# Loading the first head's value rows into another buffer, and making its third quarter of values right behind the first

## The edit

The rows of head 0 go to the buffer `ev` (unused until the first block is copied out) in place of spare room in `rhs`. The first two quarters are loaded as soon as SyncE has issued its last x tile, the third when the last degree pass is done. The third quarter of the values is made ahead of `sem_inc(s.bank_free, 2)` and of the masks of q = 2 to 5; before, it was made after them.

```diff
-        seq0 = spare[:, seq0_at:prod0_at].rearrange("p (t d) -> p t d", d=DH)
+        ev_all = ev.rearrange("p k b c -> p (k b c)")
+        seq0 = [ev_all[:, at:at + CT * DH].rearrange("p (t d) -> p t d", d=DH)
+                for at in (1056, 1056 + CT * DH, 0, CT * DH)]
...
-                sp.dma_start(seq0[:, c * CT:(c + 1) * CT, :], seq_ld[0, c, :, :, :]).then_inc(seq0_loaded[c], DMA)
-
-            sp.wait_ge(s.proj_written, 2 * NT)
-            for c in range(NB - 1):
+                sp.dma_start(seq0[c], seq_ld[0, c, :, :, :]).then_inc(seq0_loaded[c], DMA)
+
+            for c in range(2):
                 load_seq0(c)
+            sp.wait_ge(s.degree_made, NT)
+            load_seq0(2)
...
-                rows, cols = seq0[:, ts, :], colB[:, 0, ts, :]
+                rows, cols = seq0[c], colB[:, 0, ts, :]
...
-                    nc.vector.tensor_tensor(prod0[:, :, 0:DH], seq0[:, ts, :],
+                    nc.vector.tensor_tensor(prod0[:, :, 0:DH], seq0[c],
...
             first_values(0, 0, 0)
+            first_values(2, 7, 2)
             nc.vector.sem_inc(s.bank_free, 2)
...
             make_pos(first[2])
             make_neg(first[2])
-            first_values(2, 7, 2)
             make_pos(first[3])
```

## What the kernel has to compute

```python
seq = (x @ W_seq).reshape(N, H, DH)                  # N 4096, H 16, DH 64
score1 = jnp.einsum('nhd,d->hn', seq, a1)
score2 = jnp.einsum('nhd,d->hn', seq, a2)
scores = leaky_relu(score1[:, :, None] + score2[:, None, :], 0.2)
scores = scores + (1.0 - adj)[None, :, :] * MASK_VAL
attn = jax.nn.softmax(scores, axis=-1)
hidden = jnp.einsum('hij,jhd->ihd', attn, seq).reshape(N, D_IN)
hidden = elu(hidden @ W_out + b_out)
return layernorm(x + hidden)
```

## The kernel as it stood

| | us |
|---|---|
| time, median of 3 (lowest, highest) | 2634.68 (2633.24, 2636.03) |
| profiled execution, its span | 2635.82, 2633.6 |
| TensorE busy | 2591.9 (98%) |
| VectorE busy | 2341.8 (89%) |
| ScalarE busy | 2090.9 (79%) |
| last x tile's load issued | 367.30 |
| last two adjacency loads issued | 381.45 and 382.99 |
| last degree pass of ScalarE ends | 404.60 |
| first three loads of head 0's rows issued, from | 408.73 |
| VectorE makes the first quarter of values | 418.71 to 422.95 |
| VectorE makes the third quarter of values | 432.62 to 439.80 |
| GpSimd makes the second and fourth quarter | 422.87 to 440.79 |
| ScalarE makes the nine early compares of block 1 | 451.62 to 461.08 |
| TensorE's first product of block 1 | 462.80 |

### Profiler output for the unedited kernel

The page is one execution under the profiler, slowest core; times in us unless marked ns, Lnnn a source line. Parts: engine busy times, 40 slices in busy tenths (PEclk is TensorE's granted clock), DMA queues, the critical chain, the costliest instruction groups (busy, mean ns, idle before and its releaser), DMA issues.

```text
span 2633.6 us, 85944 instructions
## 1 busy us (share of the span) xinstructions
PE 2591.9 (98%) x36620; PEld 2224.1 (84%) x36620; DVE 2341.8 (89%) x3435; ACT 2090.9 (79%) x2006; POOL 134.6 (5%) x141
## 2 busy tenths in 40 slices
PE   8999997999999999999999999999999999999998
PEld 4555556999999999999999999999999999944443
DVE  6787678999999999999999999999999998766666
ACT  5656569999999999999999999999999999622222
POOL 3342002000000000000000000000000000000000
PEclk9999998999999999999999999999999999999999
DMA  8787672111111121112111211111121111456554
GB/s 243 221 210 188 167 172 69 33 33 36 38 40 33 37 44 34 33 37 44 33 37 34 44 32 37 39 39 33 37 45 32 35 31 37 116 148 157 150 149 130
DMA packets 319517, 204.58 MB, mean 78 GB/s; under 512 B 280848, under 2 KB 281360, under 8 KB 315280
## 3 DMA queue, kind: packets, MB, share of 16 engines
q1 hardware_dynamic: 298512, 127.21, 20.5%
q0 software_dynamic: 7040, 41.95, 7.5%
q10 hardware_dynamic: 13824, 33.56, 3.3%
HBM read 164.13 MB, written 55.31 MB: 83 GB/s over the span
## 4 chain that ended last, share of the span: by engine, by line
PE 74%; issue 16%; DMA 6%; ACT 1%; DVE 1%; POOL 1%; ACTq 0%; POOLq 0%; SPq 0%; DVEq 0%
PE ps L1056 70%; DMA adj_in<-in_adj 6%; PE ps L969 1%; PE ps L970 1%; PE ps L971 1%; POOL adj_odd L358 1%; ACT adj_in L458 0%; POOL rstd L439 0%; ACT state L541 0%; PE ps L959 0%; ACT seq_o L475 0%; PE ps L987 0%; ACT adjT L468 0%; ACTq L478 0%; DMA hid_d<-vbuf 0%
## 5 line engine op out<-in xcount | busy, mean ns | idle before, releaser
L511 ACT ACTIVATE state<-s1row,s 128x1024 int8<-128x1024 f32 x1512 | 1593.6, 1141 | 36.9 <-PE ps L1056 36.9
L1056 PE MATMUL ps<-rhs,state 128*128 128x130 f16 x16384 | 1221.5, 220 | 9.0 <-DVE state L719 5.7
L1056 PE MATMUL ps<-rhs,neg 128*128 128x130 f16 x16384 | 1222.4, 220 | 0.0
L1056 PEld LDWEIGHTS ps<-rhs,state 128*128 128x128 fp8e4 x16384 | 1005.0, 97 | 9.7 <-issue 9.4
L1056 PEld LDWEIGHTS ps<-rhs,neg 128*128 128x128 fp8e4 x16384 | 1004.5, 97 | 0.0
L719 DVE SCALAR_TENSOR_TENSOR state<-state,adjT 128x1024 uint32<-128x1024 uint32 x512 | 626.3, 1223 | 27.8 <-ACT state L511 16.3
L708 DVE TENSOR_SCALAR state<-s1row,s 128x1024 uint8<-128x1024 f32 x504 | 376.7, 747 | 0.0
L727 DVE TENSOR_SCALAR neg<-state 128x2048 uint16<-128x2048 uint16 x512 | 352.9, 689 | 9.5
L536 ACT ACTIVATE ev<-ps 128x1040 f32<-128x1040 f32 x128 | 133.0, 1039 | 85.3 <-PE ps L1056 85.2
L969 PE MATMUL ps<-w_hi,xT_hi 128*128 128x512 f16 x496 | 188.7, 380 | 8.3 <-DVE xT_lo L626 8.2
L970 PE MATMUL ps<-o_w,hT_hi 128*128 128x512 f16 x512 | 194.0, 379 | 0.0
(11 more groups left out here) (106 smaller groups left out, 1753.4 us busy)
## 6 DMA issues: line engine op xcount, KB each, us to landing
s1row<-s_d SPq DMA_DIRECT2D x63, 512.0 KB, 4.3
xin<-in_x SPq DMA_DIRECT2D x32, 512.0 KB, 6.9
adj_in<-in_adj POOLq DMA_DIRECT2D x16, 1024.0 KB, 13.9
adj_odd<-in_adj POOLq DMA_DIRECT2D x16, 1024.0 KB, 9.7
seq_d<-seq_o ACTq DMA_DIRECT2D x64, 256.0 KB, 7.1
hid_d<-vbuf SPq DMA_DIRECT2D x128, 128.0 KB, 2.6
xres<-in_x SPq DMA_DIRECT2D x32, 512.0 KB, 4.9
out<-ybuf ACTq DMA_DIRECT2D x32, 512.0 KB, 4.9
```

The costliest lines, as they stand in the source:

```text
L511: nc.scalar.activation(state[:, slot, jj, :].bitcast(I8), s1row[:, slot_row, :], ACT.Sign, scale=-1.0, bias=ns2[:, head, j:j + 1]).then_in ...
L1056: return nc.tensor.matmul(ps[:, k, br * V2:(br + 1) * V2], m[:, sl, jj, k * P:(k + 1) * P].bitcast(F8), rhs[:, par, j, br, :], start=start ...
```

## Timing with the edit

Run time stayed within half a per cent, up by 0.13%.

| | before | changed |
|---|---|---|
| time, median of 20, us | 2636.65 | 2639.62 |
| lowest, highest | 2632.67, 2640.90 | 2637.54, 2645.06 |
| profiled execution, its span | 2635.82, 2633.6 | 2638.68, 2636.6 |
| ratio (95% interval) | | 1.0013 (1.0008 to 1.0019) |

What follows compares the result with a forecast made beforehand. TensorE, held up by VectorE, was taken to set the time. The 8.2 us less T won in block 0 is hardly kept; block 1 0 to 2.2 us later and up to 2.6 of half clock gave plus 1.5: 2636.2 us, range 2632 to 2640.

Steps and rivals of the forecast that it cites:

- the path: Block 0 into block 1: late bank release delays TensorE, then ScalarE's compare of q = 8 and copy-out, then block 1.
- its sum: Whole kernel: plus 1.5 us, between minus 1 and plus 4.8.
- What can be won: TensorE in block 0: 5.66 us gap before q = 6 and some 2.6 us of half clock, together 8.2 us.
- The moved work holds up the release: Start of block 0: moved values stand ahead of the bank release, so TensorE starts later by their whole length T.
- It takes long because GpSimd works beside it: VectorE's third quarter: 7.2 us beside GpSimd, 4.2 for the first quarter without it; new place contended, T 5 to 7.2.
- The earlier loads free nothing: Loads of head 0's rows: they fall in a quiet stretch before 381 us and free nothing that waits.
- ScalarE's wait and block 1's delay: ScalarE's compare of q = 8 needs q = 0 done; block 1 starts 0 to 2.2 us later, TensorE idles about 3.
- The half clock behind the new gap: TensorE behind the idle gap ahead of block 1: may bring a second half-clock stretch, up to 2.6 us more.
- the low end given to the moved work's length: VectorE's moved third quarter: T of 5 us, at which q = 0 ends at 433.9 and block 1 starts 0 us later.
- The forecast's way to a slower result: T 7.2 or more and clock falling in the new gap: 2.2 + 2.6 us plus later ScalarE catching-up, 2640.5 us.
- The weight of 0.87 on a change within 0.2%: Whole kernel's time: chance 0.87 within 0.2%, 0.05 faster by over 0.2%, 0.08 slower by over 0.2%.

## Looking back

### Why the forecast had the path right and its sum too low

Times here are counted from VectorE's first operation on the first quarter of values. The main cause, outright: VectorE's moved work stands ahead of the bank release, so TensorE starts 6.3 us later; ScalarE, whose compares had run without a break until then, must wait 1.87 us for a ring slot, and brings its first copy-out 1.65 us later; TensorE has by then no work left, stops 2.84 us ahead of block 1, and runs its first 64 products there at a lowered clock, 1.63 us more. Inside block 0 TensorE comes out 1.6 us ahead (8.3 us of gap and lowered clock gone, 6.3 us of later start and 0.35 us of slower first products added); the 4.47 us ahead of and in block 1 turn that into a loss of 2.8.

Two runs show it. In the changed kernel's profile the first product of q = 2 of block 2 comes 2.81 us later than before. With the release put back ahead of the third quarter, ScalarE ran unbroken, and 1.93 of the 2.81 us were gone by block 2; the remaining 0.88 us came with a gap of 2.63 us ahead of block 1 and the same 1.63 us of lowered clock. With some 6 us of compares cut out of ScalarE's chain, and TensorE's start just as late, the kernel took 2634.89 us against 2636.10 for before (ratio 0.9995, 0.9985 to 1.0005), where the changed kernel had 1.0013, and TensorE reached q = 2 of block 2 4.12 us sooner than in the changed kernel. Wherever ScalarE's compares stayed unbroken and TensorE waited for the copy-out, block 1 began 43.28 to 43.35 us after the count's start, whether TensorE had started at 5.02 or at 8.70; it was 44.09 before the change and 45.27 after it. So in these kernels no more than 0.8 us could be won at the start of block 1 without touching ScalarE.

- **What can be won: right.** The forecast took 5.66 us of gap before q = 6 and 2.6 us of half clock behind it. Both went; the second measured 2.62 (the 43 products missing from the forecast's window of 5 us come to 2.4; the slow stretch ran on a little past it).
- **The moved work holds up the release: right, with a small error in its size.** It was expected to take 5 to 7.2 us; it took 6.82, and TensorE's wait for the release rose from 3.36 to 9.64 us. TensorE started 6.29 us later and not the whole 6.82, since the 0.78 us between the last value and the first product shrank to 0.21; in turn its first 64 products took 5.56 us, not 5.21. Put behind the release again, the values let TensorE start at the old time, 5.02 us after the count's start.
- **It takes long because GpSimd works beside it: right.** With GpSimd held back until VectorE was done, the same work took 4.23 us. In the changed kernel's trace an eight-column copy of VectorE takes 0.92 in place of 0.17 us, and ends within 0.03 us of GpSimd's product, which began before it:

```profile
423.38 1.05 POOL L416 TENSOR_TENSOR vbuf<-ev,ident_f 128x512 f32<-128x512 f32 x1
423.54 0.92 DVE L845 COPY rhs<-rhs 128x8 f32<-128x8 f32 x1
424.37 0.68 DVE L846 TENSOR_TENSOR rhs<-ev,rhs 128x512 f32<-128x512 f32 x1
424.38 0.73 POOL L419 COPY vbuf<-rhs 128x8 f32<-128x8 f32 x1
```

  The Trainium skill, page "SBUF — State Buffer", section "Who interferes with whom", states that VectorE in a mode that uses two ports, which a copy can enter, contends with GpSimd for the pair they share: whichever issues first has it for its whole instruction, and the other is blocked. The four rows agree with it: the copy waits out the product, and GpSimd's next copy (0.73 us; 0.20 for the first such copy in the trace of before) ends 0.06 us after VectorE's product. Which mode the copy ran in, no row shows.
- **The earlier loads free nothing: right**, as far as it can be measured. With the buffer and the loads alone the time was 2636.40 against 2636.73 us, ratio 0.9995 (0.9985 to 1.0004). That kernel's profile has a shorter gap before q = 6, 4.47 us in place of 5.66; whether that comes from the loads or from the way the two engines met there was not tried.
- **ScalarE's wait and block 1's delay: right in kind, the second too large.** The forecast had ScalarE's compare of q = 8 wait for TensorE's late q = 0, the first copy-out come as much later, and TensorE idle about 3 us ahead of block 1. By its own sum, work of 6.8 us gives a wait of 1.8; it was 1.87, and the idle gap 2.84. Block 1 was to begin as much later; it began 1.18 us later by the count, because before the change the copy-out had been about half a microsecond ahead of TensorE.
- **The half clock behind the new gap: here the step failed.** The forecast said that the gap "may bring" a stretch at half clock of up to 2.6 us, and its sum of 1.5 us leaves room for only a small part of that. It came in all three profiles with a gap of 2.6 us or more ahead of block 1 (2.63, 2.84 and 2.88 us), and cost 1.63 us in the changed kernel. Together with the low end given to the moved work's length (5, where the profile of before already had 7.2 beside GpSimd), that made the sum plus 1.5 us; the measured terms give 1.18 + 1.63 = 2.81. The kernel came out 2.97 us slower by the medians. The forecast's way to a slower result, work of 7.2 us and a fallen clock, named this pair, and priced it at 2.2 + 2.6 us and more. The forecast time of 2636.2 us, reckoned from a before of 2634.68, was 3.4 us low, of which 2.0 is the before itself, which later runs put at 2636.65. That 2639.62 lies inside the range of 2632 to 2640 is owed to the width of the range.
- **The weight of 0.87 on a change within 0.2%** fits: the ratio of 1.0013 lies within that bound; but all of its interval is above 1, so this is a small loss, not none.

### What to carry to other kernels

Before work is moved ahead of a wait, ask what other signal stands behind its new place: here one semaphore increment, two lines below, started TensorE. When a gap of the busiest engine is closed, read the next engine in the chain for its own breaks: ScalarE had none through 24 compares, and so about half of the gap moved to where ScalarE's result was needed. With the copy-out put ahead of three compares, TensorE waited a block later, 1.40 and 0.91 us, for VectorE's masks; with eight compares cut short it did not wait anywhere behind its first product, up to 520 us.

### What the runs showed of the hardware

- TensorE's clock fell to 1.2 GHz soon after gaps of 2.63 us (the release put back ahead of the third quarter) and 2.84 us (the changed kernel): in both, 0.67 of full speed was granted over the 5.2 us behind. It did not fall after gaps of 1.22, 1.40 and 1.69 us, where 1.00 was granted. The lowered stretch begins a little after work resumes. In the changed kernel, behind the gap of 2.84 us, the first groups of four still take 0.23 us each, and from 465.21 on 0.43. The Trainium skill, page "TensorE: Matmul & The Clock Gate", section "What's actually happening", puts the gate's setting down to how busy the array has been of late; these rows agree. With the release put back, busy times and granted clock behind the gap of 2.63 us:

```profile
461.20:466.40 5.20, 5.20 (x65) 5.20 (x65) 2.85 (x5) 3.82 (x4) 0.00 (x0) 0.67 0.00 0
```

The changed kernel behind its gap of 2.84 us:

```profile
464.71 0.39 PE L1059 MATMUL ps<-rhs,state 128*128 128x130 f16 x4
464.94 0.48 PE L1059 MATMUL ps<-rhs,neg 128*128 128x130 f16 x4
465.21 0.64 PE L1059 MATMUL ps<-rhs,state 128*128 128x130 f16 x4
465.65 0.64 PE L1059 MATMUL ps<-rhs,neg 128*128 128x130 f16 x4
```

- So a wait may pay for itself: with GpSimd held back, TensorE stopped 1.69 us for it in block 0 and then only 1.22 us ahead of block 1, and the 1.63 us of half clock did not come. That the split of the idle time spared them is a reading of one profile, not tried by itself.
- VectorE's nine operations for the third quarter took 6.82 us beside GpSimd's like work and 4.23 us without it.
